# A transformer layer on eight cores: the first block's query projections as one stream, and the x buffer handed back in quarters

**Profile.** One profiled execution on the slowest core, in us unless ns is written; L12 is line 12 of the kernel. 1 busy time (PEld: TensorE's weight loads), 2 busy tenths in 40 slices (PEclk: granted clock), 3 DMA queues, 4 the chain that ended last, 5 costly groups with the idle time before them and its releaser, 6 DMA issues.

```text
span 5873.1 us, 90451 instructions; the slowest of 8 cores (5853.6 to 5873.1 us)
## 1 busy us (share of the span) xinstructions
PE 5593.1 (95%) x26000; PEld 2499.9 (43%) x26000; DVE 3899.7 (66%) x4423; ACT 3307.8 (56%) x3643; POOL 445.1 (8%) x808
## 2 busy tenths in 40 slices
PE   6999998999989999999999999999999999999995
PEld 2444444443434444344444443444444434444342
DVE  5645544888877866866667778666677786664534
ACT  6455542888877755655555557565555575561110
POOL 0122212000000000100000000000000000000001
PEclk9999999999999999999999999999999999999998
DMA  9899996655565532544534434345344343445433
GB/s 282 243 288 286 281 274 175 107 95 85 98 110 144 166 100 88 163 139 138 149 114 131 136 122 150 131 139 155 116 130 137 121 148 133 139 139 182 159 120 130
DMA packets 309547, 901.74 MB, mean 154 GB/s; under 512 B 43600, under 2 KB 56144, under 8 KB 288080
## 3 DMA queue, kind: packets, MB, share of 16 engines
q1 hardware_dynamic: 236304, 688.29, 38.8%
q0 software_dynamic: 72768, 207.67, 14.1%
HBM read 784.65 MB, written 195.04 MB: 167 GB/s over the span
## 4 chain that ended last, share of the span: by engine, by line
PE 71%; ACT 3%; DVE 3%; issue 2%; DMA 2%; ACTq 0%; DVEq 0%; POOL 0%; SPq 0%; POOLq 0%
PE PS L1227 43%; PE PS L1284 14%; PE PS L1271 13%; ACT A L1305 2%; DMA RF<-A 1%; DVE A L1565 1%; DMA A<-x 1%; DVE A L1562 1%; PE PS L1233 0%; PE PS L1234 0%; DVE A L1389 0%; DVE A L1579 0%; ACT A L1319 0%; DVE A L1575 0%; PE PS L1230 0%
## 5 line engine op out<-in xcount | busy, mean ns | idle before, releaser
L1227 PE MATMUL PS<-A 128*128 128x512 bf16 x12544 | 3045.3, 380 | 48.3 <-DMA A<-x 15.4
L1305 ACT ACTIVATE A<-PS,A 128x1024 bf16<-128x1024 f32 x2048 | 2265.5, 1115 | 1370.3 <-PE PS L1271 1250.6
L1389 DVE TENSOR_TENSOR A<-A 128x1024 f32<-128x1024 f32 x1536 | 1842.0, 1221 | 292.8 <-ACT A L1305 276.2
L1227 PEld LDWEIGHTS PS<-A 128*128 128x128 fp8e4 (+1 forms) x12544 | 1229.5, 98 | 1548.0 <-issue 89.8
L1284 PE MATMUL PS<-A 128*128 128x512 bf16 x4096 | 1220.9, 380 | 75.4 <-ACT A L1305 71.7
L1271 PE MATMUL PS<-A 128*128 128x512 bf16 x4096 | 1221.4, 380 | 0.0
L1284 PEld LDWEIGHTS PS<-A 128*128 128x128 bf16 x4096 | 385.3, 98 | 601.5 <-issue 177.7
L1271 PEld LDWEIGHTS PS<-A 128*128 128x128 bf16 x4096 | 400.3, 98 | 486.4 <-issue 8.4
L398 PE MATMUL PS<-A 128*128 128x512 bf16 x2048 | 463.8, 387 | 48.8 <-ACT A L300 39.5
L401 PE MATMUL PS<-A 128*128 128x512 fp8e4 x2048 | 451.7, 381 | 12.7 <-DVE A L544 12.7
L1385 DVE TENSOR_TENSOR A<-A 128x1024 f32<-128x1024 bf16 x256 | 312.9, 1222 | 112.3 <-ACT A L1305 112.2
(11 more groups left out here) (96 smaller groups left out, 2456.4 us busy)
## 6 DMA issues: line engine op xcount, KB each, us to landing
A<-WBS SPq DMA_DIRECT2D x128, 1056.0 KB, 6.0
A<-x SPq DMA_DIRECT2D x384, 256.0 KB, 8.0
A<-wq SPq DMA_DIRECT2D x128, 512.0 KB, 12.7
A<-wo SPq DMA_DIRECT2D x128, 512.0 KB, 6.5
A<-WQS SPq DMA_DIRECT2D x128, 512.0 KB, 3.6
A<-WOS SPq DMA_DIRECT2D x128, 512.0 KB, 3.4
RF<-A POOLq DMA_DIRECT2D x192, 256.0 KB, 4.8
A<-RF SPq DMA_DIRECT2D x192, 256.0 KB, 3.0
```

The costliest lines, as they stand in the source:

```text
L1227: last = t.matmul(out, W[:, j, :], rhs, start=(j == 0), stop=(j == x.n - 1))
L1305: s.activation(tk.pt[g % 4], c.ps[:, 1024 * (g % 2):1024 * (g % 2) + 1024], AF.Exp, bias=c.negu[:, i % RUN:i % RUN + 1]).then_inc(tk.ex, 1)
L1389: v.tensor_tensor(tk.acc[p % 2], tk.acc[p % 2], tk.pt[g % 4], ALU.add).then_inc(tk.ac, 1)
```

**Starting point.**

| what | us |
|---|---|
| median of 3 runs | 5892.73 |
| lowest of them | 5874.81 |
| the profiled execution | 5874.66 |
| its span on the slowest core | 5873.1 |
| PE (TensorE) busy | 5593.1 (95%) |
| DVE (VectorE) busy | 3899.7 (66%) |
| ACT (ScalarE) busy | 3307.8 (56%) |

**Reference program.**

```python
def bitnet_linear(x, weight, scale_param):
    s = jnp.maximum(jnp.mean(jnp.abs(weight), axis=1), 1e-08)
    y = jnp.einsum('bsi,oi->bso', x, jnp.sign(weight / s[:, None]))
    return y * (s * scale_param)

q, k, v = (bitnet_linear(x, w, sc) for each of q, k, v)      # 32, 8, 8 heads
attn = softmax(einsum('bhqd,bhkd->bhqk', q, k) / sqrt(128))  # each k/v head serves 4 heads
o = bitnet_linear(einsum('bhqk,bhkd->bhqd', attn, v), o_weight, o_scale)
x = layernorm(x + o)
ffn = x @ base_w.T + base_b + 2.0 * lora(x, top 2 of 8 experts by x @ gate_w.T)
x = layernorm(x + ffn)
```

**Change tried.** In block 0 the projections are planned by a function of their own. It gives, for each step g (16 to a unit), how many projection matmuls have been issued by then: 32 in the first 13 steps, then 36 in every 16 steps until head 31 is done, none until step 450, and 128 (heads 32 to 35) over the remaining 62 steps of the block. The first units of block 1 keep a lead of four and then three heads. TensorE signals after the matmuls 7, 15 and 23 of heads 31, 63 and 95, and GpSimd issues each quarter of the reload after its signal instead of all four after the last matmul.

```diff
--- before.py
+++ after.py
@@ -712,6 +712,7 @@
         self.bank, self.before, self.recent = [], [], [None, None]
         self.head = []
         self.open, self.closed = None, 0
+        self.part = None
         self.order()
         self.weights()
         self.count()
@@ -805,6 +806,8 @@
         if q == 0:
             return 1 if u < 28 else 2
         a = 15 if q == 1 else 13
+        if q == 1 and u < 10:
+            return 4 if u < 5 else 3
         if u < a:
             return 2
         if u < 19:
@@ -819,6 +822,9 @@
         last = 32 * NQT
         for i in range(last):
             q, u = i // 32, i % 32
+            if q == 0:
+                nq = self.first_block_unit(i, nq, norms)
+                continue
             fills, stats, rows = self.side(q, u)
             todo = [(k, a, b) for k, a, b in fills]
             first, end = 0, 16
@@ -876,6 +882,44 @@
                 self.gate_turn()
         self.tail()
 
+    TURN, RESUME = 31, 450
+
+    def queries_by(self, g):
+
+        if g < 13:
+            return 32 * (g + 1) // 13
+        if g < self.RESUME:
+            return min(32 + 36 * (g - 12) // 16, 32 * self.TURN)
+        return 32 * self.TURN + 128 * (g + 1 - self.RESUME) // (512 - self.RESUME)
+
+    def first_block_unit(self, i, nq, norms):
+
+        for p in range(NP):
+            g = 16 * i + p
+            self.toks.append(("S", g + 1))
+            if i and p == 3:
+                self.whole("D", 0, i - 1)
+            while norms and (norms[0][0] <= g or p == 15 and norms[0][1] == i + 1):
+                h = norms.pop(0)[1]
+                self.whole("N", h // 32, h)
+            n = self.queries_by(g) - (self.queries_by(g - 1) if g else 0)
+            while n:
+                if self.part is None:
+                    self.part = [self.fill("Q", nq // 32, nq), 0]
+                f, pos = self.part
+                m = min(32 - pos, n)
+                self.mm(f, pos, pos + m)
+                n -= m
+                self.part[1] += m
+                if pos + m == 32:
+                    norms.append((g + 2, nq))
+                    nq += 1
+                    self.part = None
+            self.toks.append(("V", g))
+            self.step()
+            self.gate_turn()
+        return nq
+
     def gate_turn(self):
 
         for j in range(len(self.toks) - 1, -1, -1):
@@ -1077,6 +1121,7 @@
         self.ll = sem(c, "lora_place")
         self.wbs = sems(c, "wb_cast", 4)
         self.xl = sems(c, "x_block_load", 4)
+        self.xf = sem(c, "x_quarter_used")
         self.resl = sems(c, "res_load", 3)
         self.rinl = sems(c, "ln_load", 2)
         self.rts = sems(c, "row_store", 2)
@@ -1225,6 +1270,8 @@
                     t.wait_ge(tk.lo, x.qt + 1)
                 rhs = c.XG[:, j, :] if k == "Q" else tk.loww if j == 32 else AO[:, j, :]
                 last = t.matmul(out, W[:, j, :], rhs, start=(j == 0), stop=(j == x.n - 1))
+                if k == "Q" and x.x in (31, 63, 95) and j in (7, 15, 23):
+                    last.then_inc(tk.xf, 1)
         elif k == "N":
             t.wait_ge(tk.qa, x.x + 1)
             last = t.matmul(out, c.onesb, tk.qsq, start=True, stop=True)
@@ -1605,12 +1652,16 @@
                 g.wait_ge(tk.rt_, u + 1)
                 g.dma_start(c.RF["OF".index(x.kind)].ap()[x.qt, x.x, :, :],
                             tk.rt[u % 2]).then_inc(tk.rts[u % 2], 16)
-        elif tok[0] == "M" and tok[3] == 32 and pl.fills[tok[1]].x in (31, 63, 95) \
-                and pl.fills[tok[1]].kind == "Q":
+        elif tok[0] == "M" and pl.fills[tok[1]].kind == "Q" and pl.fills[tok[1]].x in (31, 63, 95):
 
             qt = (pl.fills[tok[1]].x + 1) // 32
-            g.wait_ge(tk.fu, pl.comp[tok[1]])
             for j in range(4):
+                if not tok[2] < 8 * j + 8 <= tok[3]:
+                    continue
+                if j < 3:
+                    g.wait_ge(tk.xf, 3 * (qt - 1) + j + 1)
+                else:
+                    g.wait_ge(tk.fu, pl.comp[tok[1]])
                 g.dma_start(c.XG[:, 8 * j:8 * j + 8, :],
                             c.x.ap()[qt, 8 * j:8 * j + 8, :, :].rearrange("a p b -> p a b")
                             ).then_inc(tk.xl[j], 16)
```

**Outcome.** Faster: a run takes 0.8% less time than it did.

| | median of 10 runs, us | lowest | profiled execution | its span |
|---|---|---|---|---|
| before | 5904.36 | 5874.81 | 5874.66 | 5873.1 |
| after | 5847.97 | 5819.86 | 5819.86 | 5818.3 |

The ratio is 0.992, with a 95% interval of 0.9894 to 0.9947: 47 us of 5880, between 31 and 62.

A forecast was written before the change was run, and what follows sets the result against it. TensorE was taken to bound the kernel, at 95% of the span. Block 0's 32 us, less 5 for the gap, plus 20 at the first turn gave 47 us off about 5885: 5838 us, 5810 to 5870 with 8 in 10.

The forecast's parts named there:

- 32 of the 48 us: Block 0, 1030 to 1690 us: spreading projections over all 16 steps wins back 32 of 48 us that TensorE loses.
- evacuations of queries at drifting steps: Block 0: ScalarE's query evacuations still hold some exponentials up, so only 32 of 48 us are credited.
- The gap without projections before the turn: Between head 31 and head 32: eleven steps without any projection cost 11 x 0.45 = 5 us.
- A unit has 103 matmuls then, 22.2 us packed, against 99 in about 23.0: Block 0 units: 36 projection matmuls over 16 steps, 2.25 a step, make 1.34 us a step, above the exponential's 1.116 us.
- The first turn: Turn to block 1, 1720 to 1780 us: 27 us lost, 20 us taken as won by handing x back in quarters.
- each is asked for some 22 steps, 30 us, before head 32 needs it: First turn: each quarter of x is requested 30 us ahead, against a landing 29.0 us after issue.
- The later turns show no such wait and give nothing: Turns after the first: no wait for x like the first turn's, so no gain credited.
- The way to a slower kernel: VectorE and ScalarE bursts, 0.1 us on each of 450 steps, and reload stalls: 5915 us; over 2% slower had chance 0.02.

**Why the prediction was right, and which of its terms were off.**

The main cause is the placement of the projections in block 0. Before, the last three of a unit's 16 steps had only scores and P·V to give TensorE, 4 matmuls or 0.86 us against an exponential of 1.116 us. A 500 us stretch of block 0 held 2143 weight loads, one to a matmul, where 2325 fit. With the projections spread over all 16 steps it holds 2236, and TensorE's waits for the exponential, 13.8 us in that stretch before, are gone. With the new plan alone, x being reloaded in one piece, the kernel took 5849 and 5851 us against 5877, 27 us of the 47. That it is mostly the placement was shown by changing one factor at a time: spreading the old 32 matmuls evenly gave 2208 loads, putting the new 36 into 13 steps gave 2158. The time lost in a unit went from 1.8 us to 1.1 us by the even placement at 32 and from 1.7 us to 0.9 us at 36; more matmuls in the same 13 steps changed it by 0.1 us.

Point by point (the three turns are where the x of block 1, 2 and 3 is reloaded; a gain at one place is read from the moment at which the same weight load, counted from the start, begins):

- The forecast was 47 us off, a ratio of 0.992, and a time of 5838 us in a range of 5810 to 5870. Measured are a ratio of 0.992, 47 us (31 to 62), and a median of 5848 us.
- Block 0 was credited with 32 of the 48 us that TensorE loses there. The mechanism held, the size was a little less: up to load 7000 of 26000, shortly before the turn, the whole change gained 26.7 us and the new plan alone 26.3. The forecast's reason for what would not be won back was that evacuations of queries at drifting steps hold exponentials up. No run isolates it.
- The gap without projections before the turn was put at 5 us. Two 10 us stretches there hold 72 loads of 93: 4.5 us. The forecast counted eleven steps in it; the plan leaves ten bare (440 to 449).
- "A unit has 103 matmuls then, 22.2 us packed, against 99 in about 23.0" was right as far as it goes, but a unit takes 23.0 us after the change too, since 0.9 us is lost in it. The gain lies in four more matmuls a unit, which are missing later from block 1.
- The first turn was over-sized. The forecast took 20 us of the 27 lost while x is reloaded; it read 154 matmuls from 1720 to 1780 us, where core 1 has 148 weight loads, so 28 us were lost. With the quarters alone the kernel gained 7 to 8 us there, and together with the new plan the quarters add as much (7.8 us by the loads from 1600 to 1800 us). The step that failed is "each is asked for some 22 steps, 30 us, before head 32 needs it", set against a landing of 29.0 us: that was the median of four DMAs in flight together. The last of the four, the one that TensorE waits for after the change, took 33.8 to 40.0 us over the eight cores before and takes 34.5 to 37.7 us after. On every core of the changed kernel a 1 MB copy of weights is issued by GpSimd between the third quarter and the last, and lands between them. TensorE still waits 4.8 to 8.0 us for the last quarter, and in or right behind that wait each core has a 10 us stretch with a granted clock of 0.62 to 0.88, between the engine's two levels of 1.2 and 2.4 GHz in the mean.
- "The later turns show no such wait and give nothing" was wrong. They show no wait for x. But at the second turn before, a row store issued by GpSimd behind the four reload DMAs took 31.6 us, its median being 5.2; VectorE waited 6.9 to 13.4 us for such a store on all eight cores and TensorE stopped for up to 6.8 us. With the quarters alone TensorE stopped there on none of the four cores that were read, and the 250 us around it hold 1159 loads where the mean was 1133: 5.6 us, 9 us on the core that lost most. The third turn gave another 3 us; VectorE had waited 5.7 to 12.2 us for a row store there too.
- So the total is in part luck. Block 0 gave 27 us where 32 were credited, and the gap cost 5 as foreseen; the first turn gave 8 us from the quarters instead of 20, and the two later turns some 9 instead of none. In separate runs the parts add up to about the whole: 27 us for the new plan and 18 us (7 to 28) for the quarters against 47 (31 to 62).
- The way to a slower kernel, bursts of ScalarE and VectorE on every step, did not come about. It shows in part where 32 even matmuls a unit leave the steps at 1.29 us: there the exponential waited for VectorE 192 times in 500 us, 37.7 us in all.

On the row store behind the reload: in the Trainium skill, the page "DMA: Bandwidth & Descriptors", section "SWDGE vs HWDGE vs iDMA", states that only one software queue is allocated for GpSimd's DMAs, and in its part "Two DMAs through the same engine are not ordered" that within one queue of one DMA engine descriptors start in order. The trace agrees: on all eight cores, at the second and third turn, before the change and after it, the first row store behind the reload landed 0.5 to 2.3 us after the last quarter. On core 0, at the second turn, that was 31.6 us after its issue before and 20.2 us after, where the median store landed in some 5 us. No run sent the stores by another queue.

On the packed rate: the page "TensorE: Matmul & The Clock Gate" of the Trainium skill, section "Wait — 56ns, not 53.3ns?", gives 215.7 ns from start to start for 512 columns at the full clock. The trace has 2325 loads in 500 us of block 1, 215.1 ns each, 0.3% less.

What stays open: the 0.9 us that a unit still loses, whose cause no run isolates; how much of the first turn would be saved if the reload were finished in time, for instance with the weight copy issued behind the last quarter, which was not tried; and a lead of 3.6 us that the profiled execution of the changed kernel has before the main stage, where the change does nothing, with cores of that execution 9 us apart.

**What to carry to other kernels.**

Where a bounding engine is fed step by step beside a fixed-length operation of another engine, look at the steps, not at the mean: filler work that leaves even three of sixteen steps bare costs time in every unit (1.7 to 1.8 us of 23 here), and the same work spread evenly wins back two fifths to a half of it here. An early release of a buffer is worth what it does for the last piece; compare the landing of the slowest transfer, not the median, and look at what else is issued in front of it. And when a large reload shares a queue with small stores, look for the store's reader: the stall can stand under the name of an engine two waits away.

**What the runs showed of the hardware that was not expected.**

- Four DMAs of 1 MB issued within 2.7 us by GpSimd took 17.6 to 37.0 us each to land; spread over 15.7 us, with a fifth of 1 MB ahead of the last, they took 13.4 to 36.4 us. The DMA engines' busy share was 1.04 to 1.16 in most 10 us stretches of either.
- GpSimd's DMAs landed in the order of their issue around all three reloads, on every core. A store of 256 KB issued 10 us after the last of four such DMAs took 31.6 us instead of 5.2 and landed 0.7 us behind that one; the next store landed 0.6 us behind it, though it was issued 11.4 us later.
- A stall of TensorE costs more than its length: 10 us with a 4.7 us stop in it, at a granted clock of 0.69, hold 16 weight loads instead of 46, so 6.5 us are lost.
